# Fifth layer of an eight-layer stack: both tiles of a group in one instruction, and three scalings on ScalarE

### Which function is being tuned?

```python
# end of the fourth layer (L1_ffn): shared expert and the two best of seven
out = shared_out
for e in range(E_ROUTED):
    out = out + w[..., e:e + 1] * _expert(x, rg[e], ru[e], rd[e])
# fifth layer (L2_xattn): 4 heads of 32, one head of keys and values
xn, mn = _rmsnorm(x, rms_scale), _rmsnorm(mem_seq, rms_scale)   # x comes layer-normed
q = einsum('BTD,NDH->BTNH', xn, q_w)
k, v = einsum('BSD,cKDH->cBSKH', mn, kv_w)
q = _apply_rope(q, q_pos) * HEAD_DIM ** (-0.5)
k = _apply_rope(k, k_pos)
logits = einsum('BTKGH,BSKH->BKGTS', q, k)
probs = softmax(where(mem_mask, logits, MASK_FILL))
enc = einsum('BKGTS,BSKH->BTKGH', probs, v)
x = x + tanh(g_xattn[2]) * einsum('BTNH,NHD->BTD', enc, out_w)
```

### What was edited?

From the scores on, both tiles of a group go through one step: one softmax of 128x512, one exponential, one eviction of the transposes, one output division, one residual. Matmuls of the values use 64 columns of the transposed probabilities, so that the result for each half of the rows lands beside the others, and reciprocal and division work on all 128 rows. The rotation multiplies by cosine and sine in one instruction. ScalarE scales the gathered expert rows by their weights (item L), scales the context rows (item M), and runs this layer unrolled. VectorE then adds the scaled rows, both tiles at a time.

```diff
     l2x = Layer(4, "l2x", stages(
-        "S0 L++ F+ S1 Q+ T0- T1- P0 A0- P1 A1- K+ N0 M++ X0- X1- N1 W0- V+ W1-"),
+        "S0 L++ F+ Q+ T0- P0 A0- K+ M++ X0- W0- V+"),
...
-            layer.score_ring = Ring((0, 2) if layer is not L2X else (0,), TPG, dict(base))
+            layer.score_ring = Ring((0, 2), TPG, dict(base)) if layer is not L2X else Ring((0,), 1, dict(base))
...
# TensorE, scores, values
+                        for tile, h, hb in itertools.product(range(TPG), range(4), range(2)):
...
+                            last = mm(ps[hb * S:(hb + 1) * S, h, tile * S:(tile + 1) * S],
+                                      qT[rows, g.par, 0, tile * P + hb * S:tile * P + (hb + 1) * S],
+                                      k_rope(g.par)[rows, 2 * tile + hb, :])
...
-                            for c in range(2):
-                                last = mm(o[:, c * 132:(c + 1) * 132], pT[:, t, c, :],
-                                          v_rope(g.par)[:, 2 * t:2 * t + 2, :])
+                            for tile, c, hb in itertools.product(range(TPG), range(2), range(2)):
+                                toks = slice(hb * S, (hb + 1) * S)
+                                at = (2 * tile + c) * 66
+                                last = mm(o[toks, at:at + 66], pT[:, tile, c, toks], v_rope(g.par)[:, 2 * tile + hb, :])
...
# ScalarE
+                if kind == "L" and layer is L2X:
+                    n = g.tile(0) // TPG
+                    act.wait_ge(n_got[n % 2], 64 * (n // 2 + 1))
+                    for k, t in itertools.product(range(2), range(TPG)):
+                        share = weight1[:, k * NT + n * TPG + t:k * NT + n * TPG + t + 1]
+                        last = nc.scalar.activation(yg1[:, g.par, k, t, :], yg1[:, g.par, k, t, :], ACT.Identity,
+                                                    scale=share)
+                    last.then_inc(s_share.sem, 1)
+                    return
+                if kind == "M" and layer is L2X:
+                    act.wait_ge(s_rstd.sem, s_rstd.after(g, 0))
+                    act.wait_ge(s_ctx.sem(g), s_ctx.all(g))
+                    wait_drained(layer.front_ring, g.back(2), 0)
+                    for t in range(TPG):
+                        nc.scalar.activation(ctxn[:, g.par, t, :], ctx_sb[:, g.par, t, :], ACT.Identity,
+                                             scale=rstd[:, 2 + t:3 + t]).then_inc(s_xn.sem, 1)
+                    return
...
-            traverse(act, do, start, top2, experts)
+            traverse(act, do, start, top2, experts, unrolled=(L2X,))
...
# VectorE, statistics
-                    dve.wait_ge(n_got[n % 2], 64 * (n // 2 + 1))
-                    for k, t in itertools.product(range(2), range(TPG)):
-                        at = k * NT + n * TPG + t
-                        if k == 1:
-                            dve.wait_ge(s_res.sem, s_res.after(g, t))
-                        dve.scalar_tensor_tensor(out=xt(g, t), in0=yg1[:, g.par, k, t, :],
-                                                 scalar=weight1[:, at:at + 1], in1=xt(g, t),
-                                                 op0=ALU.mult, op1=ALU.add).then_inc(s_res.sem, 1)
-                    dve.wait_ge(s_res.sem, s_res.after(g, 3))
+                    dve.wait_ge(s_share.sem, s_share.after(g, 0))
+                    xs = x_sb[:, n * TPG:(n + 1) * TPG, :]
+                    dve.tensor_tensor(xs, xs, yg1[:, g.par, 0, :, :], ALU.add).then_inc(s_res.sem, 1)
+                    dve.wait_ge(s_res.sem, s_res.after(g, 0))
+                    dve.tensor_tensor(xs, xs, yg1[:, g.par, 1, :, :], ALU.add).then_inc(s_res.sem, 1)
+                    dve.wait_ge(s_res.sem, s_res.after(g, 1))
...
# VectorE, normalise
-                if layer is L2X:
-                    for t in range(TPG):
-                        dve.tensor_scalar(ctxn[:, g.par, t, :], ctx_sb[:, g.par, t, :], rstd[:, 2 + t:3 + t], None,
-                                          ALU.mult).then_inc(s_xn.sem, 1)
...
# VectorE, rotation
-                    dve.tensor_tensor(c1, v(bank(b, GT)), cos, ALU.mult).then_inc(s_rope.sem, 1)
-                    dve.tensor_tensor(c2, v(bank(b)[:, GT:2 * GT]), sin, ALU.mult).then_inc(s_rope.sem, 1)
-                    dve.wait_ge(s_rope.sem, s_rope.after(g, n + 1))
+                    dve.tensor_tensor(terms, bank(b).rearrange("p (a b s) -> p a b s", a=2, s=S), both,
+                                      ALU.mult).then_inc(s_rope.sem, 1)
+                    dve.wait_ge(s_rope.sem, s_rope.after(g, k))
...
# VectorE, output
+                        dve.reciprocal(inv, src[:, :, 64:66]).then_inc(s_rv.sem, 1)
+                        dve.wait_ge(s_rv.sem, s_rv.after(g, 0))
+                        dve.tensor_tensor(o_sb[:, :, :].rearrange("p t (c a d) -> p (t c) a d", a=2, d=32),
+                                          src[:, :, 0:64].rearrange("p n (a d) -> p n a d", a=2),
+                                          inv.unsqueeze(3).to_broadcast([P, 4, 2, 32]), ALU.mult).then_inc(drained[b], 1)
...
+                        dve.scalar_tensor_tensor(out=xs, in0=bank(b, GT).rearrange("p (t d) -> p t d", d=D),
+                                                 scalar=tgate[:, layer.n:layer.n + 1], in1=xs,
+                                                 op0=ALU.mult, op1=ALU.add).then_inc(drained[b], 1)
```

More of the change, by code:

```diff
@@ L386, in build @@
         k_pool = [ctx.enter_context(nc.semaphore(f"k_pool{i}")) for i in range(2)]
-        s_rope = step("s_rope", l2x=4)
+        s_rope = step("s_rope", l2x=2)
         s_xhi = step("s_xhi", l0x=1, l3x=1)
@@ L391, in build @@
         s_wlo = ctx.enter_context(nc.semaphore("s_wlo"))
[L392 to L395, removed]
+        s_mx = step("s_mx", **dict(att, l2x=1))
+        s_masked = step("s_masked", l1x=2, l2x=1)
+        s_sub = step("s_sub", l0f=2, l1x=2, l2x=1)
+        s_exp = step("s_exp", l0x=2, l1x=2, l2x=1, l3x=2)
         s_sum = step("s_sum", l0x=2, l3x=2)
-        s_rv = step("s_rv", l0x=2, l0f=1, l1x=2, l2x=2, l3x=2)
+        s_rv = step("s_rv", l0x=2, l0f=1, l1x=2, l2x=1, l3x=2)
         s_probs = step("s_probs", l0x=2, l3x=2)
@@ L405, in build @@
         s_rank = step("s_rank", l0f=1)
-        s_res = step("s_res", l2x=4, l3x=2)
+        s_res = step("s_res", l2x=2, l3x=2)
+        s_share = step("s_share", l2x=1)
         def sem(name):
@@ L458, in build @@
         steps = [s_stats, s_aggr, s_veps, s_rstd, s_xn, s_rope, s_mx, s_masked, s_sub,
-                 s_exp, s_sum, s_rv, s_probs, s_route, s_rexp, s_acc, s_mix, s_relu, s_upd, s_rank, s_res, s_xhi, s_chi, s_clo]
+                 s_exp, s_sum, s_rv, s_probs, s_route, s_rexp, s_acc, s_mix, s_relu, s_upd, s_rank, s_res, s_share, s_xhi, s_chi, s_clo]
         ident = w("ident")
@@ L852, in gather_pair @@
                 if n >= 2:
-                    pool.wait_ge(s_res.sem, s_res.after(g.back(2), 3))
+                    pool.wait_ge(s_res.sem, s_res.after(g.back(2), 1))
                 for k, t in itertools.product(range(2), range(TPG)):
@@ L1018, in front @@
                     for t in range(TPG):
-                        pe.wait_ge(s_xn.sem, s_xn.after(g, t))
+                        pe.wait_ge(s_xn.sem, s_xn.after(g, t if layer is not L2X else 3))
                         last = nc.tensor.transpose(o[:, t * P:(t + 1) * P], xn[:, g.par, t, :], ident)
@@ L1022, in front @@
                         for t in range(TPG):
-                            pe.wait_ge(s_xn.sem, s_xn.after(g, 2 + t))
                             last = nc.tensor.transpose(o[:, GT + t * P:GT + (t + 1) * P], ctxn[:, g.par, t, :], ident)
@@ L1152, in do @@
                         pe.sem_inc(s_ready, 1)
-                        for h, hb in itertools.product(range(4), range(2)):
+                        for tile, h, hb in itertools.product(range(TPG), range(4), range(2)):
                             rows = slice(ROPE_D * h, ROPE_D * (h + 1))
-                            last = mm(ps[hb * S:(hb + 1) * S, h, 0:S],
-                                      qT[rows, g.par, 0, t * P + hb * S:t * P + (hb + 1) * S],
-                                      k_rope(g.par)[rows, 2 * t + hb, :])
+                            last = mm(ps[hb * S:(hb + 1) * S, h, tile * S:(tile + 1) * S],
+                                      qT[rows, g.par, 0, tile * P + hb * S:tile * P + (hb + 1) * S],
+                                      k_rope(g.par)[rows, 2 * tile + hb, :])
                     if layer in (L0X, L3X):
@@ L1175, in do @@
                         pe.wait_ge(s_exp.sem, s_exp.after(g, t))
+                    if layer is L2X:
+                        b = take(ring, g, u)
+                        for tile, c in itertools.product(range(TPG), range(2)):
+                            last = nc.tensor.transpose(bank(b)[:, (2 * tile + c) * P:(2 * tile + c + 1) * P],
+                                                       probs[:, g.par, 0, (2 * tile + c) * P:(2 * tile + c + 1) * P], ident)
```

(68 more changed lines are left out.)

### What does the profiler show before the change?

How to read it: one execution, slowest core, us unless ns; L and a number is a source line. 1 busy time by engine, 2 the same in 40 slices (tenths; PEclk the granted TensorE clock), 3 DMA queues, 4 the chain that set the end, 5 groups by cost and what they waited for, 6 DMA issues and landing times.

```text
span 3791.2 us, 103822 instructions
## 1 busy us (share of the span) xinstructions
PE 3156.9 (83%) x37986; PEld 2452.3 (65%) x37986; DVE 2570.1 (68%) x7302; ACT 1777.5 (47%) x4143; POOL 1137.2 (30%) x1185
## 2 busy tenths in 40 slices
PE   6999986888886999978899957776497999999855
PEld 5888873555553665558889935555496777777744
DVE  5766655777775777877654469998325666666589
ACT  4667763666664444442233312222244656666511
POOL 1222223333332333326700034444402233232211
PEclk9999997999998777777999967876699999999956
DMA  3000001000002000011167621110461000000000
GB/s 100 8 8 8 8 4 29 8 7 7 8 7 76 18 18 17 17 16 40 61 245 253 232 76 34 34 34 20 138 215 32 13 14 16 14 14 13 8 18 26
DMA packets 166015, 181.57 MB, mean 48 GB/s; under 512 B 45824, under 2 KB 142848, under 8 KB 165120
## 3 DMA queue, kind: packets, MB, share of 16 engines
q1 hardware_dynamic: 139728, 139.20, 11.3%
q0 software_dynamic: 25600, 28.64, 2.8%
q10 hardware_dynamic: 432, 10.19, 0.7%
HBM read 65.58 MB, written 33.03 MB: 26 GB/s over the span
## 4 chain that ended last, share of the span: by engine, by line
PE 40%; issue 20%; DVE 20%; POOL 9%; DMA 5%; SPq 2%; ACT 2%; DVEq 0%; POOLq 0%; ACTq 0%
PE ps L969 34%; PE ps L1181 4%; DMA scr_y<-acc 4%; POOL probs L947 3%; POOL arena_b L856 3%; DVE oT L2058 2%; DVE mx L1946 2%; POOL scr L882 2%; PE ps L1020 1%; DVE probs L1948 1%; POOL rstd L924 1%; DVE den L1959 1%; DVE mx L1942 1%; DVE xn L1856 1%; ACT pT L1595 1%
## 5 line engine op out<-in xcount | busy, mean ns | idle before, releaser
L969 PE MATMUL ps<-small,xcT 128*64 128x64 f32 (+6 forms) x2976 | 411.3, 352 | 78.6 <-DVE oT L2058 45.2
L947 POOL TENSOR_TENSOR probs<-probs,den 128x1024 f32<-128x1024 f32 x128 | 243.2, 1901 | 765.2 <-DVE den L1961 765.2
L1595 ACT ACTIVATE pT<-ps 128x512 f32<-128x512 f32 (+1 forms) x576 | 304.8, 572 | 207.6 <-PE ps L1181 205.1
L969 PE MATMUL ps<-small,oT 128*64 128x128 f32 (+1 forms) x2304 | 325.3, 292 | 31.1 <-ACT oT L1603 19.4
L969 PEld LDWEIGHTS ps<-small,oT 128*64 128x64 f32 (+1 forms) x2304 | 279.2, 152 | 76.5 <-ACT oT L1603 26.6
L1181 PE MATMUL ps<-small,probs 128*128 128x128 f32 x2176 | 320.9, 291 | 7.5 <-ACT pT L1595 3.1
L1603 ACT ACTIVATE oT<-ps 64x512 f32<-64x512 f32 x512 | 288.9, 588 | 81.1 <-PE ps L969 78.2
L1181 PEld LDWEIGHTS ps<-small,probs 128*128 128x128 f32 x2176 | 257.9, 149 | 100.9 <-issue 43.2
L924 POOL TENSOR_TENSOR rstd<-veps,neghalf 128x2 f32<-128x2 f32 (+1 forms) x192 | 147.1, 766 | 579.5 <-DVE veps L1848 394.0
L935 POOL DMA_DIRECT2D arena_a<-kT x416 | 217.2, 528 | 278.7 <-ACT kT L1533 261.2
L969 PE MATMUL ps<-arena_b,qT 64*64 64x64 f32 (+3 forms) x10056 | 283.9, 233 | 9.4 <-DVE probs L1932 6.7
(11 more groups left out here) (293 smaller groups left out, 7200.9 us busy)
## 6 DMA issues: line engine op xcount, KB each, us to landing
wbuf<-parts SPq DMA_DIRECT2D x70, 704.0 KB, 3.5
wbuf<-parts_b SPq DMA_DIRECT2D x39, 512.0 KB, 3.0
scr_y<-acc SPq DMA_DIRECT2D x109, 128.0 KB, 3.4
xcT<-in_ctxT SPq DMA_DIRECT2D x96, 128.0 KB, 2.1
arena_a<-kT SPq DMA_DIRECT2D x608, 8.0 KB
xcT<-scr SPq DMA_DIRECT2D x70, 128.0 KB, 2.3
arena_a<-kT POOLq DMA_DIRECT2D x416, 8.0 KB
xn<-scr SPq DMA_DIRECT2D x39, 128.0 KB, 2.2
```

Of the source, the lines that this page charges most:

```text
L947: pool.tensor_tensor(pr, pr, rv[:, t, 0:nh].unsqueeze(2).to_broadcast([P, nh, S]), ALU.mult).then_inc(s_probs.sem, 1)
L969: return nc.tensor.matmul(o, lhsT, rhs, start=start, stop=stop, skip_group_check=True)
L1595: nc.scalar.activation(pT[:, t, 4 * j:4 * j + n, :].rearrange("p c t -> p (c t)"), bank(b, n * P), ACT.Copy).then_inc(drained[b], 1)
```

### What were the times without the change?

| what | value |
|---|---|
| time, median of 3 runs | 3796.74 us (3793.6 to 3798.47) |
| the profiled execution's own time | 3793.02 us |
| its span | 3791.2 us |
| TensorE, VectorE, ScalarE, GpSimd busy, whole span | 83%, 68%, 47%, 30% |
| gathers of the fifth layer, first and last start | 2192.8 and 2559.9 us |
| 2420 to 2560 us: TensorE, VectorE, ScalarE, GpSimd busy | 102.80, 127.90, 37.86, 61.01 us of 140 |
| granted TensorE clock in the same stretch | 0.78 of full speed |

### What was expected?

It took GpSimd's gather loop, nearly without slack, as the bound: 0.8 us loop growth plus 0.2 for TensorE's chain, over 31 groups +31, less about 5 at the end, so 3797 + 26 = 3823 us, range 3798 to 3850.

### Did it help?

The edit cost 0.92% of the run time.

The changed kernel takes 3830.57 us (median of 8 runs, 3819.94 to 3841.87) against 3796.35 us before (10 runs): 34.2 us more, a ratio of 1.0092 with a 95% interval of 1.0076 to 1.0107. The profiled execution has a span of 3832.1 us.

A forecast was written before the change was run, and what follows sets the result against it.

The forecast's parts named there:

- The loop has no slack: GpSimd's gather loop in the fifth layer: 6.28 power and gathers, 1.80 landing, about 3.3 additions and statistics, 11.4 of 11.45 us.
- Work taken from VectorE is worth nothing here: VectorE's division, context scaling and joined instructions: about 2.5 us of a group saved, none of it in the gather loop.
- The scalings cost 1.0 to 1.1 with the handoff: Four ScalarE scalings of 128x128 before VectorE's additions: about 0.27 us each, 1.0 to 1.1 with the handoff, in series.
- Two joined additions give back 0.26: VectorE's additions of expert rows: two joined ones (0.88 us) replace 1.14, giving back 0.26 in the gather loop.
- The loop grows by 0.8: Gather loop with scalings added and joined additions subtracted: about 0.8 us longer, to 12.2 or 12.3 us.
- A single TensorE chain, where two interleaved ones stood, costs 0.2 more: TensorE's projections, transposes, values and output: one tile chain is harder to hide at clock 0.78, 0.2 us more allowed.
- The last iterations return about 5: The layer's last iterations, which have no gathers: about 5 us come back there.
- The strongest way to a faster kernel: Landing and gather issue have hidden slack, VectorE stays the bound: 2.5 us of 32 groups off, 3717 us; chance faster 0.12.

### Why was the prediction right, and where its sizes were off?

The forecast was 3823 us, slower by 26; measured were 3830.6, slower by 34.2. The main cause is that four scalings on ScalarE were put between the landing of the gathers and VectorE's additions, inside a loop that already set the pace: the power on GpSimd, the next four gathers behind it in GpSimd's order, their landing, the sum, the statistics, and the next power. With these scalings alone put into the old kernel the time was 31.0 us above the old one (3789.9 us beside it); with them alone taken out of the changed kernel, and the weighted sum back on VectorE, it was 3787.5 us, equal to the old one (ratio 0.9994). With the gathers merely issued ahead of the power, which cuts the loop, the changed kernel took 3741.8 us.

Point by point:

- **The loop has no slack (right for half the groups).** The forecast read two powers 11.45 us apart as the period. The mean was 11.73: VectorE idled for a gather in 16 of 32 groups, but 11 of the 31 periods were 12.0 us, and there it had waited for TensorE instead. With the gathers issued ahead of the power, the old kernel's period fell to 11.14, but the first three groups make most of that; the later ones went from 11.77 to 11.51, with short groups of 11.19 and long ones of 12.02. So a second bound stood 0.26 us behind the loop in the short groups and ahead of it in the long ones.
- **Work taken from VectorE is worth nothing here (right).** The forecast counted 2.5 us of a group; VectorE's busy time fell from 10.6 us (289.5 of 320 us, times 11.73) to 8.7 us (215.4 of 320, times 12.91), so 1.9, with the 0.26 of the joined additions among them. With everything but the scalings in place it fell to 8.9 (245.1 of 320, times 11.62), so by 1.7, which bought 0.11 us a group and no time that could be measured.
- **The scalings cost 1.0 to 1.1 with the handoff (too small).** They took 1.28 us and 0.03 for the handoff. One took 386 to 389 ns. The forecast had used an eviction of the same shape that has no scale given as one value per partition, at 277 ns. The Trainium skill, in "ScalarE: Activation LUTs", section "What ACT_TABLE_LOAD costs", puts an activation with constant scale and bias at 186 ns and 0.833 ns an element, and adds about 93 ns for every operand given as one value per partition. By these figures 128 elements are estimated at 293 and 386 ns; the trace agrees for the scaling, with 386, and is 16 ns below for the eviction, with 277.
- **Two joined additions give back 0.26 (right).** From VectorE's first addition to the next power it took 3.21 us, and 3.47 in the old kernel, where the forecast had put 3.3. The landing took 1.61 us to the start of the scalings, where the forecast had 1.80. The loop came to 12.43 us in a group that it bounds, against 12.2 to 12.3.
- **The loop grows by 0.8 (the size by luck).** The scalings alone, put into the old kernel, made the mean period 12.51, so 0.77 more. But by the forecast's own sum with the measured price they add 1.31 less 0.26, or 1.05, to a loop of 11.45. The forecast's price was too small and its starting period was below the mean, and the two errors cancel.
- **A single TensorE chain, where two interleaved ones stood, costs 0.2 more (too small, and not in every group).** The whole change made a group 12.91 us, so the rest of it costs 0.40 beside the scalings. It costs nothing where TensorE's key projections ran at the higher clock level (1.13 us for four): those groups take 12.40 us, no more than with the scalings alone. Where they ran at the lower level (2.08 us) the groups take 13.13, and VectorE mostly comes to the additions late from a softmax that had waited for TensorE, 1.25 us in the group from 2262.19 to 2275.76, which took 13.57. The joined chain is in both kinds of groups, so the 0.40 goes with the chain at the lower clock, and not with the joining by itself. What lowers the clock stays open. The granted clock of this stage is 0.62 of full speed with the whole change, 0.69 with the sum back on VectorE and 0.78 with the scalings alone. ScalarE takes the eviction of the next transposed rows behind the scalings, and TensorE waited 74.3 us of 320 for it with the whole change and 23.1 with the sum back on VectorE; but with the scalings alone it waited 77.9 us at the clock of 0.78. No run moved that eviction ahead of the scalings.
- **The last iterations return about 5 (too large).** From the last power to the next layer's first normalising it was 30.0 us before and 27.6 after, so 2.4.

In measured terms, 31 periods that are 1.18 longer, less 2.4 at the end and 0.2 at the start, give the 33.8 us by which the layer grew in the trace. The scalings alone make 31 times 0.77, or 24, by the period, and 25.3 by the length of the layer. Of their 31.0 by time, the other 6 us lie outside this layer's trace.

The strongest way to a faster kernel was that landing and gathers had slack which the trace hides, so that VectorE's relief would count. It did not: in the old kernel VectorE idled for a gather in 16 of 32 groups, and the relief counted only once the loop was cut.

### What carries over to other kernels?

Before work is moved off the busiest engine, look for a loop through another engine's queue: here GpSimd issued the next gathers behind an operation that needed the last gathers' result, and a helper placed between landing and use put its 1.31 us into that loop, and held up the work that stood behind it in its own order. If a load may be issued ahead of an operation that waits, put it ahead: the same instructions in another order brought the old kernel 22.8 us, and took the changed one from 34.2 us above the old to 48.1 us below it. An engine that is 91% busy and a loop that it stands in can share the bound, so take the period from many groups, not from two.

### What did the runs show of the hardware that was not expected?

A scaling of 128x128 that cost VectorE 279 ns (the context's) cost ScalarE 391 ns; four in a row took 1.28 us, about 0.30 us apart. TensorE's granted clock in this stage moved with the order of the other engines' work: 0.62 with the change, 0.69 with the sum back on VectorE, 0.79 with the gathers first (all from 2220 to 2540 us), though TensorE's own program for a group is the same in all three. In the kernel before it was 0.77. In the changed kernel it had been idle for 5.21 and 4.13 us ahead of two of the sets of query projections that ran at the lower level (2.07 us), and for 2.58 us ahead of one at the higher (1.13 us); but one after 1.17 us of idling ran at the lower level too.
